# A four-layer graph network on one core: the first layer's edge tiles and their ranges of destinations

### What does this kernel compute?

```python
s = s @ W_nl0; v = einsum('nmi,mk->nki', v, W_nl1)
w = relu(edge_feature @ W_fc1) @ W_fc2          # 64 features an edge -> 224 weights
w0, w1, w2, w3, w4 = split(w, [64, 128, 160, 192])
xs, xv = s[dst], v[dst]                         # rows by destination
tp = concat(w0*xs, w3*dot(xv, sh1), w1*xs*sh1, w2*xv, w4*cross(xv, sh1))   # 480 an edge
agg = segment_sum(tp, src) / 32                 # sums by source
```

### Which lines change?

In the first layer each tile has a window of its own instead of each pair. At the 24 borders one tile is repeated instead of a pair, so the first layer has 808 tiles in 202 groups instead of 832 in 208. The later layers keep their 208 groups. TensorE reads four window numbers into registers at each group instead of sixteen at every eighth. In the repeated groups SyncE issues four feature loads and four key loads of one tile each instead of two of each of a pair. The tile windows and the border tiles are worked out in the setup; 24 counting instructions on VectorE in the second layer, and one load, are dropped, and `place` serves the fourth layer where `src_f` did.

```diff
+FIRST_GROUPS = GROUPS + MORE // GROUP
...
+        border_shift = sb("border_shift", [P, MORE])
...
-        place = sb("place", [P, UNITS + MORE])
+        place = sb("place", [P, TILES + MORE])
...
-            return 16 * min(g // n + 1, GROUPS // n) + 32 * max(0, (g - GROUPS) // n + 1)
+            return 16 * min(g // n + 1, GROUPS // n) + 16 * GROUP * max(0, (g - GROUPS) // n + 1)
...
-            load(U.firstI, a["unit_first"].partition_broadcast(P))
+            load(U.firstI, a["tile_first"].partition_broadcast(P))
...
-                    for i in range(2):
-                        unit = more[2 * (g - GROUPS) + i]
-                        sp.dma_start(E.attr[0:64, b, i * 256:(i + 1) * 256],
-                                     attrs64.rearrange("k (u n) -> k u n", n=256)[:, bass.ds(unit, 1), :]
+                    for t in range(GROUP):
+                        tile = more_tiles[GROUP * (g - GROUPS) + t]
+                        sp.dma_start(E.attr[0:64, b, t * P:(t + 1) * P],
+                                     attrs64.rearrange("k (e n) -> k e n", n=P)[:, bass.ds(tile, 1), :]
...
-                    for i in range(2):
-                        unit = more[2 * (g - GROUPS) + i]
-                        sp.dma_start(E.keys[:, b, 2 * i:2 * i + 2].rearrange("p t w n -> p (t w n)"),
-                                     keys16.rearrange("(u n) -> u n", n=512)[bass.ds(unit, 1), :]
+                    for t in range(GROUP):
+                        tile = more_tiles[GROUP * (g - GROUPS) + t]
+                        sp.dma_start(E.keys[:, b, t].rearrange("p w n -> p (w n)"),
+                                     keys16.rearrange("(e n) -> e n", n=2 * P)[bass.ds(tile, 1), :]
...
-            unrolled(ALL_GROUPS, [(-2, edge_keys), (0, edge_scalars)])
+            unrolled(FIRST_GROUPS, [(-2, edge_keys), (0, edge_scalars)])
...
-                if l == 1:
-                    sp.dma_start(B.firstI, a["tile_first"].partition_broadcast(P)).then_inc(s.tiles_in, 16)
...
-            unrolled(ALL_GROUPS, [(0, scatter)])
+            unrolled(FIRST_GROUPS, [(0, scatter)])
...
-                for table in (src_i, src_f):
-                    act.activation(table[:, to:to + 2], table[:, 0:TILES].rearrange("p (u t) -> p u t", t=2)[:, bass.ds(unit, 1), :]
-                                   .rearrange("p o t -> p (o t)"), ACT.Copy).then_inc(s.borders_copied, 1)
-                for table in (y, aux):
-                    act.activation(table[:, to:to + 2, :].rearrange("p t c -> p (t c)"),
-                                   table[:, 0:TILES, :].rearrange("p (u t) c -> p u (t c)", t=2)[:, bass.ds(unit, 1), :]
-                                   .rearrange("p o c -> p (o c)"), ACT.Copy).then_inc(s.borders_copied, 1)
-            unrolled(ALL_GROUPS, [(0, run_out), (-2, fc_out), (-3, relu_out), (0, border_units)])
+                act.activation(src_i[:, to:to + 2], src_i[:, 0:TILES].rearrange("p (u t) -> p u t", t=2)[:, bass.ds(unit, 1), :]
+                               .rearrange("p o t -> p (o t)"), ACT.Copy).then_inc(s.borders_copied, 1)
+                act.activation(y[:, to:to + 2, :].rearrange("p t c -> p (t c)"),
+                               y[:, 0:TILES, :].rearrange("p (u t) c -> p u (t c)", t=2)[:, bass.ds(unit, 1), :]
+                               .rearrange("p o c -> p (o c)"), ACT.Copy).then_inc(s.borders_copied, 1)
+                tile, to = act.snap(own_tiles[k], min_val=0, max_val=TILES - 1), TILES + k
+                act.activation(src_f[:, to:to + 1], src_f[:, bass.ds(tile, 1)], ACT.Copy).then_inc(s.borders_copied, 1)
+                act.activation(aux[:, to, :], aux[:, bass.ds(tile, 1), :].rearrange("p o c -> p (o c)"),
+                               ACT.Copy).then_inc(s.borders_copied, 1)
+            unrolled(FIRST_GROUPS, [(0, run_out), (-2, fc_out), (-3, relu_out), (0, border_units)])
...
-            def window_rows(u):
-
-                if u >= UNITS:
-                    return table[:, u - UNITS + 1, :]
-                if u % 16 == 0:
-                    n = min(16, UNITS - u)
-                    pe.load(held[0:n], window_i[0:1, u:u + n])
-                window = pe.snap(held[u % 16], min_val=0, max_val=WINDOWS - 1)
-                return table[:, bass.ds(window, 1), :].rearrange("p o c -> p (o c)")
+            def window_rows(g):
+
+                if g >= GROUPS:
+                    return [table[:, GROUP * (g - GROUPS) + t + 1, :] for t in range(GROUP)]
+                pe.load(held[0:GROUP], tile_window_i[0:1, GROUP * g:GROUP * (g + 1)])
+                return [table[:, bass.ds(pe.snap(r, min_val=0, max_val=WINDOWS - 1), 1), :].rearrange("p o c -> p (o c)")
+                        for r in held[0:GROUP]]
 
             def rows_by_dst(g):
                 b = g % 2
...
                 if g >= 2:
 
                     pe.wait_ge(s.edges_done, g - 1)
-                for i in range(2):
-                    rows = window_rows(2 * g + i)
-                    for t in (2 * i, 2 * i + 1):
-                        last = nc.tensor.matmul(rows_mm(b)[:, t, 0:DIM], E.turned[:, b, t, :], rows, start=True, stop=True)
...
-            unrolled(ALL_GROUPS, [(0, sums), (-2, edge_weights(0)), (-2, rows_by_dst), (-2, edge_weights(1)), (-3, hidden)])
+            unrolled(FIRST_GROUPS, [(0, sums), (-2, edge_weights(0)), (-2, rows_by_dst), (-2, edge_weights(1)), (-3, hidden)])
...
+            V_.tensor_copy(window_i[:], tile_window_i[:, ::2]).then_inc(dve_own, c.step())
...
+            V_.scalar_tensor_tensor(U.is_lower[:, 0:UNITS], U.window[:, ::2], U.next_lane, U.one[:, 0:UNITS], ALU.is_lt, ALU.mult,
+                                    accum_out=U.lower_counts[:, 0:1]).then_inc(dve_own, c.step())
+            dve.wait_ge(dve_own, c.n)
             V_.scalar_tensor_tensor(U.is_lower, U.window, U.next_lane, U.one, ALU.is_lt, ALU.mult,
-                                    accum_out=U.lower_units).then_inc(dve_own, c.step())
+                                    accum_out=U.lower_counts[:, 1:2]).then_inc(dve_own, c.step())
             dve.wait_ge(dve_own, c.n)
-            V_.tensor_scalar(U.by_lane, ident[:, 0:MORE], U.lower_units, None, ALU.mult).then_inc(s.counts_ready, 1)
+            tt(U.by_lane, bc(ident[:, 0:MORE], 1, 2), bc(U.lower_counts, 2, MORE), ALU.mult).then_inc(s.counts_ready, 1)
...
-                    u = 2 * g + t // 2
-                    last = V_.tensor_scalar(E.turned[:, b, t, :], E.keys[:, g % DEPTH, t, 1, :], place[:, u:u + 1], None, ALU.is_equal)
+                    e = g * GROUP + t
+                    last = V_.tensor_scalar(E.turned[:, b, t, :], E.keys[:, g % DEPTH, t, 1, :], place[:, e:e + 1], None, ALU.is_equal)
...
-                dve.wait_ge(s.tiles_in, 16)
-                V_.tensor_scalar(tile_window_i[:], B.firstI, 7, 31, ALU.logical_shift_right, ALU.bitwise_and).then_inc(dve_own, c.step())
-                V_.memset(B.one, 1.0).then_inc(dve_own, c.step())
-                yield
-                done()
-                V_.tensor_copy(B.window, tile_window_i[:]).then_inc(dve_own, c.step())
-                yield
-                done()
-                V_.tensor_scalar(src_f[:, 0:TILES], B.window, float(P), lane[:], ALU.mult, ALU.add).then_inc(dve_own, c.step())
-                yield
-                for k in range(MORE):
-                    done()
-                    V_.scalar_tensor_tensor(B.lower, B.window, float(k + 1), B.one, ALU.is_lt, ALU.mult,
-                                            accum_out=B.before[:, k:k + 1]).then_inc(dve_own, c.step())
-                    yield
-                done()
                 V_.tensor_copy(B.src, src_i[:, 0:TILES]).then_inc(dve_own, c.step())
-                V_.tensor_scalar(B.none, B.before, 0.5, 8192.0, ALU.is_lt, ALU.mult).then_inc(dve_own, c.step())
-                yield
-                done()
-                V_.tensor_scalar(B.before, B.before, -1.0, 0.0, ALU.add, ALU.max).then_inc(dve_own, c.step())
-                V_.scalar_tensor_tensor(B.shift, column[:, 1:1 + MORE], -float(P), B.none, ALU.mult, ALU.add).then_inc(dve_own, c.step())
-                yield
-                done()
-                V_.tensor_copy(B.tile_i, B.before).then_inc(dve_own, c.step())
...
-            unrolled(ALL_GROUPS, [(-2, keys_by_place), (0, edges)])
+            unrolled(FIRST_GROUPS, [(-2, keys_by_place), (0, edges)])
...
-                    return V_.tensor_scalar(T.turned[:, g % 2, t, :], T.keys[:, g % 2, t, :], src_f[:, e:e + 1], None, ALU.is_equal)
+                    return V_.tensor_scalar(T.turned[:, g % 2, t, :], T.keys[:, g % 2, t, :], place[:, e:e + 1], None, ALU.is_equal)
```

More of the change, by code:

```diff
@@ L142, in build @@
         window_i = sb("window_i", [P, UNITS], I32)
-        unit_i = sb("unit_i", [P, MORE], I32)
+        border_i = sb("border_i", [P, 2 * MORE], I32)
+        unit_i, tile_i = border_i[:, 0:MORE], border_i[:, MORE:2 * MORE]
+        border_shift = sb("border_shift", [P, MORE])
```

(73 more changed lines are left out.)

### Where does the old version spend its time?

One profiled execution on the slowest core, in us unless ns is written; L12 is line 12 of the kernel. 1 busy time (PEld: TensorE's weight loads), 2 busy tenths in 40 slices (PEclk: granted clock), 3 DMA queues, 4 the chain that ended last, 5 costly groups with the idle time before them and its releaser, 6 DMA issues. The chain is left out here.

```text
span 7302.9 us, 114744 instructions
## 1 busy us (share of the span) xinstructions
PE 6765.1 (93%) x33584; PEld 4545.9 (62%) x33584; DVE 6302.5 (86%) x17360; ACT 3832.9 (52%) x10286; POOL 4759.4 (65%) x3558
## 2 busy tenths in 40 slices
PE   6999999997799999989999993899999999998488
PEld 3544454444555555555555562788888888887366
DVE  6999999996599888868888874799999999998795
ACT  3555555553333333343333341677777777776485
POOL 2888888885277777737777753777777777775000
PEclk7999999998699999989999995899999999999798
DMA  8999999999322222212222221444444444443363
GB/s 232 177 176 175 177 177 176 176 175 190 93 63 65 64 65 66 60 37 69 68 69 69 68 50 45 94 96 97 97 98 97 97 96 96 97 97 79 96 191 100
DMA packets 555482, 786.66 MB, mean 108 GB/s; under 512 B 94513, under 2 KB 406231, under 8 KB 554615
## 3 DMA queue, kind: packets, MB, share of 16 engines
q0 software_dynamic: 326592, 425.23, 35.5%
q1 hardware_dynamic: 224038, 353.46, 15.9%
q10 hardware_dynamic: 4240, 0.64, 0.1%
HBM read 472.16 MB, written 306.82 MB: 107 GB/s over the span
## 5 line engine op out<-in xcount | busy, mean ns | idle before, releaser
L675 POOL DMA_INDIRECT fore<-node_table,src_i x1664 | 1727.8, 1038 | 647.9 <-issue 500.1
L1625 DVE TENSOR_TENSOR work<-work 128x128 f32<-128x128 f32 (+6 forms) x4942 | 2012.0, 433 | 54.2 <-DMA work<-src_sum 29.8
L789 POOL DMA_INDIRECT fore<-src_table,put_i x784 | 1357.6, 1732 | 450.2 <-ACT fore L1116 269.7
L742 POOL DMA_INDIRECT src_sum<-work,put_i x832 | 1328.6, 1597 | 400.8 <-issue 182.1
L1377 PE MATMUL bank<-work 128*128 128x384 f32 (+1 forms) x3328 | 1206.6, 506 | 17.3 <-DVE work L1625 17.0
L1377 PEld LDWEIGHTS bank<-work 128*128 128x128 f32 x3328 | 607.0, 192 | 700.1 <-issue 293.9
L948 ACT ACTIVATE work<-bank 64x512 f32<-64x512 f32 x416 | 246.1, 592 | 1433.8 <-PE bank L1344 1433.8
L1625 DVE TENSOR_TENSOR work<-work,bank 128x384 f32 (+6 forms) x2080 | 896.2, 431 | 77.3 <-issue 67.9
L1329 PE MATMUL bank<-work 128*128 128x480 f32 x1664 | 767.9, 595 | 2.2 <-DVE work L1625 1.9
L1358 PEld LDWEIGHTS bank<-w_fc,work 64*128 64x128 f32 x3328 | 532.9, 188 | 237.5 <-issue 225.4
L1358 PE MATMUL bank<-w_fc,work 64*128 64x192 f32 x3328 | 656.3, 338 | 5.4 <-ACT work L948 5.4
(11 more groups left out here) (280 smaller groups left out, 12825.9 us busy)
## 6 DMA issues: line engine op xcount, KB each, us to landing
edge_h<-work SPq DMA_DIRECT2D x196, 320.0 KB, 2.3
work<-edge_h SPq DMA_DIRECT2D x196, 320.0 KB, 3.4
work<-keys SPq DMA_DIRECT2D x196, 256.0 KB, 6.0
fore<-in_dst_row SPq DMA_DIRECT2D x196, 256.0 KB, 3.6
fore<-node_table,src_i POOLq DMA_INDIRECT x1664, 2.7
work<-in_edge_attr SPq DMA_DIRECT2D x196, 128.0 KB, 6.0
src_sum<-work SPq DMA_DIRECT2D x4, 6240.0 KB, 38.0
work<-src_sum SPq DMA_DIRECT2D x100, 240.0 KB, 4.4
```

What stands on the lines that cost most here:

```text
L675: return pool.indirect_dma_start(dst, None, table, bass.IndirectOffsetOnAxis(ap=idx, axis=0), bounds_check=bound, oob_is_err=True)
L742: pool.indirect_dma_start(src_sum[t], bass.IndirectOffsetOnAxis(ap=put_i[:, e:e + 1], axis=0), E.run[:, g % 2, t * 480:(t + 1) * 480], Non ...
L789: pool.indirect_dma_start(T.rows[:, b, t, :], None, src_table, bass.IndirectOffsetOnAxis(ap=put_i[:, e:e + 1], axis=0), compute_op=ALU.add ...
L1625: return V_.tensor_tensor(o, p, q, op)
```

### How long did it take before?

| What | Value |
|---|---|
| Median of 3 runs | 7312.9 us |
| The profiled execution's own time | 7304.86 us |
| Its span | 7302.9 us |
| Mean granted TensorE clock | 0.946 |
| TensorE matmuls, busy | 6765.1 us (93%) |
| VectorE busy | 6302.5 us (86%) |
| GpSimd busy | 4759.4 us (65%) |
| ScalarE busy | 3832.9 us (52%) |

### Faster or slower?

| | before | after |
|---|---|---|
| Median | 7310.39 us (7295.02 to 7318.77, 8 runs) | 7290.1 us (7278.27 to 7295.06, 8 runs) |
| Profiled execution, span | 7302.9 us | 7278.6 us |
| TensorE, mean granted clock | 0.946 | 0.946 |
| VectorE busy | 6302.5 us | 6241.9 us |
| GpSimd busy | 4759.4 us | 4946.0 us |

The rows of after that answer to those ahead of the prediction: to the earlier trace rows, the rows by destination (L1321 after), 152 groups at about 7.8 us as before,

A forecast was written before the change was run, and what follows sets the result against it. The prediction took TensorE to bound the first layer's edge loop, its matmuls following almost without gap. Its terms, -50 + 9 + 3 + 3 - 3 = -38 us, gave 7275 us, with a range of 7254 to 7298.

The forecast's parts named there:

- Six of twelve repeated groups removed, at 8.4 us each, 50 us: First layer's edge loop: removing six repeated groups, whose TensorE work lies on the path, saves 6 x 8.4 = 50 us.
- The six left need eight single-tile loads each, and cost 1.5 us more, 9 us together: First layer's remaining repeated groups: four feature and four key loads each make features land later, giving back 9 us.
- Setup, 3 us: Setup ahead of the first layer: 784 windows instead of 392 and more registers to load cost an estimated 3 us.
- Register loads in every group hide behind queued matmuls, 3 us: First layer, TensorE: register loads in every group instead of every eighth mostly hide behind queued matmuls; 3 us put in.
- The way by which the kernel was to end slower, 0.3 us a group: First layer: register loads stall TensorE's sequencer 0.3 us in 196 groups, 59 us, 7331 us; slower by over 0.2%: 0.05.
- The second layer's counting off VectorE, 3 us: Second layer: VectorE loses its counting, but TensorE waited for VectorE only 3.7 us there; 3 us saved.
- The sum: Whole kernel: -50 + 9 + 3 + 3 - 3 = -38 us, giving 7275 us.

### Why the prediction's direction and range held, and its sum did not

The prediction was 7275 us, a gain of 38 us; measured was 7290.1 us, inside the range of 7254 to 7298, a gain of 20 us. The main cause of the measured outcome: six groups fewer in the first layer shorten its loop by about 44 us, and the fourth layer's loop gives back 26 us (2110.3 to 2136.3), because removing instructions from VectorE's stream ahead of it moved a recurring stop of VectorE to a place where it tips GpSimd's gathers into a slower rhythm. With the change kept and the fourth layer's loop moved by 127 or 98 instructions in VectorE's stream by idle memsets ahead of it, the kernel took 7268.77 and 7269.67 us, 0.994 of before, and that loop 2110.5 us. With none of the change, 30 memsets ahead of the loop in the kernel before brought the slow rhythm: 7331.06 us against 7313.05. That the measured time lies inside the range is owed to the range's width: no term of the prediction stood for these 26 us.

- *Six of twelve repeated groups removed, at 8.4 us each, 50 us.* Right. With twelve, six and no repeated groups the first layer's loop took 1657.7, 1613.9 and 1551.3 us: the twelve had cost 8.6 to 8.9 us each, so six are worth 52 to 53 us. The 1551.3 us is of a single run.
- *The six left need eight single-tile loads each, and cost 1.5 us more, 9 us together.* Right in direction and near in size: they cost 9.4 to 10.4 us each where those of before cost 8.6 to 8.9, so 0.8 to 1.5 us more, 5 to 9 us together. SyncE's four key loads take 1.92 us to issue where two took 0.87, and its four feature loads 2.68 us where two took 1.13. The prediction had a longer wait alone; a part is TensorE's clock, which was 0.58 in the mean after a wait of 3.35 us and made eight sums take 6.16 us in place of 3.67.
- *Setup, 3 us.* Nearly right: the loop's first matmul on features starts at 121.3 to 122.5 us in four kernels with the change and six repeated groups, and at 117.9, 117.9 and 118.8 us in three without it, 3.6 us later in the mean. It is 119.8 us in the kernel with the same setup and no repeated groups.
- *Register loads in every group hide behind queued matmuls, 3 us.* Right within what can be seen: the first 195 groups took 1536.9 to 1544.8 us in those four against 1535.8 to 1537.0 us, 2.8 us more in the mean. The way by which the kernel was to end slower, 0.3 us a group, did not come about.
- *The second layer's counting off VectorE, 3 us.* Right in direction, too small: with the counting put back, the second layer's first forty groups, in which it runs, took 224.4 us in place of 217.0 to 217.7, about 7 us. The loop as a whole did not move beyond its scatter.
- *The sum.* As measured, these terms give about -47 us: -44 for the first layer's loop, which has the repeated groups and the register loads in it, +4 for the setup and -7 for the counting. The kernels with the fourth layer's loop moved measured -40 and -44, with intervals from about -35 to -56. The step that failed is the sum's silence on everything behind the second layer: it took what the diff does not touch as unchanged. The trace of before had the warning. In the fourth layer GpSimd waited for ScalarE 245.7 us in 175 groups, so it had 1.4 us of slack in a group of about 10.8 us, and its gathers took anything from 1.54 to 2.49 us, by what VectorE did beside them.

How the rhythm holds, by the durations: how long a gather takes goes with what VectorE does beside it. In the good rhythm the four gathers of a group take 1.54, 1.56, 1.89 and 1.95 us in 168 of the 196 groups of before, each beside the same VectorE work, and GpSimd then waits for ScalarE, which puts it back in step. One stop of VectorE of 0.26 us makes the fourth gather shorter (1.70) and puts the gather by destination beside other work (3.15 in place of 1.27), and the slack is gone. The stop alone does not do it: with 99 memsets in the changed kernel it delayed the same product by as much, the gather by destination took 1.87 us, and the rhythm held. There it fell in the one group of four in which TensorE idles 0.46 us at a register load and VectorE waits for ScalarE anyway. That this coincidence decides is not shown. The Trainium skill, "GPSIMD Engine Reference", section "Specifications", says that GpSimd's interfaces to SBUF are shared with VectorE and contend with instructions in a 2-port mode or with two SBUF inputs; the durations here go with it, from 1.54 to 3.65 us for one and the same kind of gather. No run took the VectorE work away from a gather's side, so that this is the contention itself is read from the durations and not shown by an experiment.

What the stop is: it follows the position in the code, at 128 instructions' distance and at the same count modulo 128 in the kernels where it shows, and one instruction decides whether it is seen (29 or 30 memsets in the kernel before). That fits the loading of instructions in blocks. The rows of the DMA queues of after have two that carry instructions (packets, MB, share):

```profile
q8 instruction: 285, 4.67, 0.3%
q14 instruction: 324, 2.65, 0.1%
```

The second moves 8.2 KB a packet, the first 16.4 KB. The Trainium skill, "Runtime: NRT & Kernel Launch", section "Instruction fetch mechanics", has blocks of 16 KiB, 256 instructions, for each engine, and calls the cost of crossing a boundary mostly hidden. The trace agrees with "mostly": in 3 of 8 traced kernels VectorE's stop is seen at all in this loop, and in 2 of these it costs anything. On the block it differs: VectorE's stop recurs at 128 instructions, and the measurement decides. That the stop is a block being loaded was not tried by itself.

### What carries over to other kernels?

Read the slack of every engine in the stages that a change does not touch: a loop in which one engine is put back in step by a wait of 1.4 us a group can leave that rhythm by a push of 0.26 us. When a change adds or removes instructions ahead of such a loop, and the loop's time moves, compare the same loop's durations in both traces before looking for a cause in the data. A loop with exactly 32 instructions a group on an engine keeps any stop that recurs every 128 instructions at one place of every fourth group; idle instructions in an idle stretch ahead of it move that stop. Here one instruction across that place was worth about 20 us: 30 memsets in place of 29 took the kernel before from level with its unpadded self (7311.92 against 7309.78) to 18 us above it (7331.06 against 7313.05), and 127 instructions, one short of a full turn, took the changed kernel from 7290.1 to 7268.77 us. When a term is small, read it where its work runs: the counting's 7 us show in forty groups and drown in the whole loop.

### What did the runs show of the hardware that was not expected?

- A stop of VectorE of 0.26 us without a wait, every 128 instructions (43.3 us here), not seen when its place is the instruction behind a long one (1.27 us), and seen when it is the first one behind a wait, or the wait two ahead of it.
- The duration of GpSimd's gather of 128 rows of 640 bytes depends on VectorE's work beside it: 1.54 us at best, 3.65 us at worst, the mean 1.73 or 2.03 us by rhythm alone.
- A wait that stands by itself in VectorE's stream is one instruction, and it vanished when a memset came behind it: 99 memsets moved the loop by 98, 29 by 28.
- Register loads of TensorE from on-chip memory in every group (196 in place of 25) cost at most a few microseconds while matmuls are queued. In the fourth layer, in the good rhythm, a load of sixteen numbers every fourth group left TensorE idle for 0.46 us.
- A wait for features of 3.35 us was followed by a granted clock of 0.58 over 6 us (1.00 in the 10 us after that), in which eight matmuls took 6.16 us in place of 3.67.
